# Reordering the start of the window groups in a deformable-convolution and expert kernel

## The chip, the cores and the metric

The kernel runs on the eight cores of one Trainium2 chip. Each core takes one image of the batch of eight; no core talks to another, and all run the same program. The metric is the device time of the slowest core in microseconds, the median of the runs.

## The reference

The input x has the shape (8, 64, 16, 16). One block is computed, in two residual steps.

First the channels are normalised at every position, and a deformable convolution is added to x. Two 3 x 3 convolutions give, for each of 8 channel groups and 9 taps, an offset (row and column) and a logit; the logits go through a softmax over the 9 taps. Each tap samples its group's 8 channels at its fractional position with bilinear weights (zero outside the image), the sample is scaled by the softmax share, and `out = einsum('bgnkhw,bgkhw,ognk->bohw', samp, attn, wt)` plus a bias gives 64 channels.

Then each of the 256 tokens of an image is normalised over its 64 channels and goes through a mixture of 16 experts: the two largest of 16 gate probabilities, made to sum to one, weigh the experts' `silu(x w1) * (x w2)` times `w3`. The result is added to the tokens.

## The kernel before, in words

The 256 tokens of an image are two tiles (0 and 1) of 128 partitions. For a tile the convolution gives 72 positions (9 taps by 8 groups), for rows, columns and logits. A bilinear sample is written as a product of hats: the row hat max(0, 1 - |row - r|) over the 4 rows of a window, and the column hat max(0, 1 - |col - c|) over the 16 columns. The five windows of an image start three rows apart; the products are made for all five, and the right one is picked afterwards.

The 18 units (2 tiles by 9 taps) are worked in nine groups of two units. A group n goes through five steps:

- its weights are built, `build(n)`: row factor times column hat, 128 x 1024 elements. VectorE builds groups 0 and 1, GpSimd groups 2 to 8. It needs the group's row weights and column hats.
- TensorE transposes them: group 0 and 1 by units, `transposes(u)` with u = 0 to 3 (L989), the others in halves, `split_transposes(n)` (L1002).
- ScalarE copies the result out of PSUM: `evacuate(u)` (L814) for units 0 to 3, `evacuate_group(n)` (L807) in two instructions for the others. A later transposition into the same bank waits for this.
- TensorE multiplies by the windows, `window_products(n)` (L1021, 32 products).
- VectorE picks the window, `pick(n)` (L582 to L591).

There is no planner: every engine has a list written out by hand, worked strictly in order, and semaphores between them. What the lists hold around the change:

TensorE: after the convolutions of tile 1 and a few products on zeros (`keep_warm`, L924) come transposes 0 and 1, four more products on zeros, the products of group 0, transposes 2 and 3 (group 1); then in turns the split transposes of group n + 1 and the products of group n.

VectorE: for tile 0 `beyond`, `count`, `trow` (L498, L502, L507: which window a row position lies in and the distance to it), the softmax steps `amax`, `ash`, `asum`, `arec`, `ashare` (L540 to L556), and `row_weights` 0 to 2 (L527, row hat times share); between them the builds of group 0 (in halves) and group 1 (L289). Then the same row work for tile 1 (chunk "c" and `soft(1, ...)`), `row_weights(3)`, which every unit of tile 1 needs, and the picks.

ScalarE: row hats in two passes (`row_weights`, L796 and L798), column hats in two passes (`abs_columns` L841 and `hat_columns` L849), the softmax's exponential (L789), the copies of the windows (`copy_windows`, L858, two instructions) and of tile 1's column positions (`copy_centres`, L864), and the evacuations. A tile's columns are worked in three parts: for tile 0 taps 0 and 1, 2 to 5, 6 to 8; for tile 1 taps 0 to 2, 3 to 5, 6 to 8. Groups 1 and 2 need part 1 of tile 0, group 3 and the first unit of group 4 part 2; group 4's second unit and group 5 need part 0 of tile 1, group 6 part 1, group 7 in part and group 8 part 2. Parts 1 and 2 of tile 1 stand in the loop behind the evacuations of groups 3 and 4:

```python
            for n in range(1, GROUPS):
                if n + 1 < GROUPS:
...
                        evacuate_group(n + 1)
                if n in (2, 3):
                    abs_columns(1, n - 1)
                    hat_columns(1, n - 1)
```

GpSimd: the column distances that those hats start from (`col_distances(tile, part)`, L364), one chunk of row distances, and the builds of groups 2 to 8. `abs_columns` of a part waits for its distances.

SyncE issues the loads at the start and the two stores at the end; all loads but the small ones have landed by the time of the groups, and none is moved.

Of the kernel before, what the change touches and what calls it, by code (L numbers as in the profile page):

```python
# [49 lines left out]
EXPERT_STEPS = tuple((0, QUAD * q, QUAD) for q in range(QUADS)) + ((1, 0, 4), (1, 4, 4), (1, 8, 4), (1, 12, 2), (1, 14, 2))  # L50
WHOLE = {0: (0, 1, 2, 3), 1: (4, 5)}

WARM = (20, 2, 4, 4)
WGT_BUFS = 4
EVAC_BUFS = 4
SPLIT_GROUP = 2
# [41 lines left out]
def block_kernel(nc, x_tokens, w_pos, w_xl, positions, small, w_out, gate, gate_bias, w1, w2, w3, out):  # L98
    with ExitStack() as ctx:
# [43 lines left out]
        beyond = sb("beyond", [P, TILES, SAMPLES, WINS - 1])  # L143
# [164 lines left out]
        def group_units(n):  # L308
            return (2 * n, 2 * n + 1)
# [21 lines left out]
        def _(pool):  # L331
# [26 lines left out]
            def col_distances(j, part):  # L358

                lo, hi = COL_PARTS[j][part]  # L360
                shape = [P, hi - lo, W]
                pool.wait_ge(s_px, j + 1)
                follow(P, s_dcol, len(COL_PARTS[0]) * j + part)
                nc.gpsimd.tensor_tensor(  # L364
                    hcol[:, SAMPLES * j + lo:SAMPLES * j + hi, :], px[:, j, lo:hi].unsqueeze(2).broadcast_to(shape),
                    col_no.unsqueeze(1).broadcast_to(shape), ALU.subtract).then_inc(s_dcol, 1)

            def build(n):
                wait_build(pool, n, group_units(n))
                follow(P, s_wgt[n], 1)  # L370
                build_weights(nc.gpsimd, n, group_units(n)).then_inc(s_wgt[n], 1)
# [31 lines left out]
            row_distances(POOL_CHUNK)  # L403
            col_distances(0, 2)
            col_distances(1, 0)
            col_distances(1, 1)
            build(2)
            build(3)
            build(4)
            col_distances(1, 2)  # L410
            build(5)
            build(6)
            first_shares()
            build(7)
# [41 lines left out]
        def _(dve):  # L456
# [31 lines left out]
            def rows(c, step):  # L488

                j, lo, hi = CHUNKS[c]  # L490
                done = s_rows[c]
                pos = banks[:, POS_BANKS[j], lo:hi]
                trow = banks[:, POS_BANKS[j], TROW_COLS][:, lo:hi]
                if step == "beyond":
                    dve.wait_ge(s_pos, j + 1)
                    dve.wait_ge(s_cst, 16)
                    shape = [P, hi - lo, WINS - 1]
                    nc.vector.tensor_tensor(beyond[:, j, lo:hi], pos.unsqueeze(2).broadcast_to(shape),  # L498
                                            first_row.unsqueeze(1).broadcast_to(shape), ALU.is_ge).then_inc(done, 1)
                if step == "count":  # L500
                    dve.wait_ge(done, ROWS_OF["beyond"])
                    nc.vector.tensor_reduce(wcount[:, j, lo:hi], beyond[:, j, lo:hi], AX.X, ALU.add).then_inc(done, 1)  # L502
                if step == "trow":
                    dve.wait_ge(done, ROWS_OF["count"])
                    if c == POOL_CHUNK:
                        trow = trow_b[:]
                    nc.vector.scalar_tensor_tensor(trow, wcount[:, j, lo:hi], -float(STEP), pos, ALU.mult,  # L507
                                                   ALU.add).then_inc(done, 1)
                shape = [P, hi - lo, ROWS]
                if step == "drow":  # L510
                    dve.wait_ge(done, ROWS_OF["trow"])
                    nc.vector.tensor_tensor(hrow[:, j, lo:hi], trow.unsqueeze(2).broadcast_to(shape),
                                            row_no.unsqueeze(1).broadcast_to(shape), ALU.subtract).then_inc(done, 1)
            def row_weights(piece):

                first, last = WROW_PIECES[piece]
                j = first // KK
                lo, hi = G * (first - KK * j), G * (last - KK * j)
                c = "a" if piece == 0 else "b" if j == 0 else "c"
                dve.wait_ge(s_rows[c], ROWS_OF["hrow"])  # L520
                if piece == 0:
                    dve.wait_ge(s_aexp, 1)
                    share = aexp[0]
                else:
                    dve.wait_ge(s_soft[j], SOFT["ashare"])
                    share = ashare
                nc.vector.scalar_tensor_tensor(  # L527
                    row_factors(first, last), hrow[:, j, lo:hi], 1.0,
                    share.rearrange("p k g -> p (k g)")[:, lo:hi].unsqueeze(2).broadcast_to([P, hi - lo, ROWS]),
                    ALU.mult, ALU.mult).then_inc(s_wrow, 1)  # L530

            def soft(j, step):

                done = s_soft[j]
                logits = banks[:, XL_BANKS[j], SAMPLES:XL].rearrange("p (k g) -> p k g", g=G)
                if step == "amax":
                    dve.wait_ge(s_xl, j + 1)
                    if j == 1:
                        dve.wait_ge(s_px, 2)
                    nc.vector.tensor_reduce(amax[:, j], logits.rearrange("p k g -> p g k"), AX.X, ALU.max).then_inc(done, 1)  # L540
                if step == "ash":
                    dve.wait_ge(done, SOFT["amax"])
                    nc.vector.tensor_tensor(ash[:, j], logits, amax[:, j].unsqueeze(1).broadcast_to([P, KK, G]),
                                            ALU.subtract).then_inc(done, 1)
                if step == "asum":
                    dve.wait_ge(s_aexp, j + 1)
                    nc.vector.tensor_reduce(asum[:, j], aexp[j].rearrange("p k g -> p g k"), AX.X,
                                            ALU.add).then_inc(done, 1)
                if step == "arec":
                    dve.wait_ge(done, SOFT["asum"])  # L550
                    nc.vector.reciprocal(arec[:, j], asum[:, j]).then_inc(done, 1)
                if step == "ashare":
                    dve.wait_ge(done, SOFT["arec"])
                    if j == 1:
                        dve.wait_ge(s_wrow, 3)
                    nc.vector.tensor_tensor(ashare, aexp[j], arec[:, j].unsqueeze(1).broadcast_to([P, KK, G]),  # L556
                                            ALU.mult).then_inc(done, 1)
# [10 lines left out]
            def build(n, units):  # L568
                wait_build(dve, n, units)
                build_weights(nc.vector, n, units).then_inc(s_wgt[n], 1)  # L570
# [92 lines left out]
            row_weights(0)  # L663
            build(0, (0,))
            build(0, (1,))
            for step in ("asum", "arec", "ashare"):
                soft(0, step)
            row_weights(1)
            row_weights(2)
            build(1, group_units(1))  # L670
            soft(1, "amax")
            rows("c", "beyond")
            soft(1, "ash")
            for step in ("count", "trow"):
                rows("c", step)
            soft(1, "asum")
            rows("c", "drow")
            soft(1, "arec")
            soft(1, "ashare")
            row_weights(3)  # L680
            pick(0)
            for n in range(1, 7):
                pick(n)
            for step in ("x1", "stats", "moments", "eps", "y"):
# [88 lines left out]
        def _(act):  # L773
# [69 lines left out]
            def hat_columns(j, part):  # L843

                lo, hi = COL_PARTS[j][part]
                n = len(COL_PARTS[0]) * j + part + 1
                cols = hcol[:, SAMPLES * j + lo:SAMPLES * j + hi, :]
                act.wait_ge(s_abscol, n)
                nc.scalar.activation(cols, cols, ACT.Relu, bias=1.0, scale=-1.0).then_inc(s_hcol, 1)  # L849
# [17 lines left out]
            abs_columns(0, 0)  # L867
            exponentials(0)
            hat_columns(0, 0)
            copy_windows()  # L870
            abs_columns(0, 1)
            copy_centres()
            row_weights("b")
            evacuate(0)
            hat_columns(0, 1)
            evacuate(1)
            abs_columns(0, 2)
            hat_columns(0, 2)
            evacuate(2)
            exponentials(1)  # L880
            abs_columns(1, 0)
            evacuate(3)
            row_weights("c")
            hat_columns(1, 0)
            for n in range(1, GROUPS):
# [34 lines left out]
        def _(pe):  # L920
# [184 lines left out]
            transposes(1)  # L1105
            keep_warm(WARM[3])
            for n in range(GROUPS):
                if 0 < n < SPLIT_GROUP - 1:
                    transposes(2 * n + 2)
                    transposes(2 * n + 3)  # L1110
                elif SPLIT_GROUP - 1 <= n < GROUPS - 1:
                    split_transposes(n + 1)
                window_products(n)
                if n == 0:
                    transposes(2)
                    transposes(3)
                if n == 5:
                    tail_transposes(0)
                    tail_last(0)
                if n == 6:  # L1120
                    tail_conv(0)
                if n == 8:
                    y_transpose(0)
# [71 lines left out]
```

## Time and profile before

| what | us |
|---|---|
| median of three runs | 56.78 (56.65 to 57.69) |
| profiled execution | 57.02 |
| spans of its cores | 53.9 to 54.8 |
| span of the slowest core, whose trace is read | 54.8 |
| TensorE busy | 46.7 (86%) |
| VectorE, ScalarE, GpSimd busy | 38.6, 28.4, 28.9 |

The share of busy time is a mean over stages; which engine sets the pace changes from stage to stage. In a timeline, times count from the first instruction of the core. A matmul's end is modelled, and a few matmul records can be missing. The cores start their work some tenths of a microsecond apart and then show the same steps. "L289" is line 289 of the kernel.

### The profile page before, as it was taken

The numbers are of one execution on the slowest core, as the hardware profiler recorded it, in microseconds if no ns is written. First come the engines' busy times: TensorE is split into PE (matmuls) and PEld (weight loads), VectorE is DVE, ScalarE is ACT, GpSimd is POOL, SyncE is SP. The second block draws the span as 40 slices with busy tenths as digits, with TensorE's granted clock in tenths as the row PEclk, the third lists the DMA queues.
The fourth block names the chain that finished last, engine by engine and source line by source line (L and its number), as shares of the span: only waits on it lengthen the run. The fifth ranks groups of instructions, "written<-read, shape, count | busy, mean of one in ns | idle before, by whom it ended". The sixth has DMA issues, their size and how long they took to land.

```text
span 54.6 us, 2156 instructions; the slowest of 8 cores (53.9 to 54.8 us)
## 1 busy us (share of the span) xinstructions
PE 46.7 (86%) x864; PEld 40.0 (73%) x864; DVE 38.6 (71%) x141; ACT 28.4 (52%) x61; POOL 28.9 (53%) x44
## 2 busy tenths in 40 slices
PE   2996799998871989999999999799999999999500
PEld 1674599986661968988979989597788989878300
DVE  3853659794896685854762767869979689979760
ACT  0350406799959939997649070898141442142200
POOL 4309501979899199999996012021040781387400
PEclk9999999999999999999999999999999999999999
DMA  0696029998800000000000000000000000001001
GB/s 0 100 168 176 27 54 264 210 231 216 311 6 0 6 12 0 0 0 12 0 0 12 0 6 0 0 12 0 0 0 6 12 0 0 0 0 24 0 0 24
DMA packets 1553, 2.58 MB, mean 47 GB/s; under 512 B 772, under 2 KB 1160, under 8 KB 1416
## 3 DMA queue, kind: packets, MB, share of 16 engines
q1 hardware_dynamic: 1248, 2.07, 15.9%
q10 hardware_dynamic: 296, 0.39, 3.5%
q8 instruction: 6, 0.10, 0.8%
q14 instruction: 3, 0.02, 0.1%
HBM read 2.39 MB, written 0.07 MB: 45 GB/s over the span
## 4 chain that ended last, share of the span: by engine, by line
PE 54%; ACT 17%; DVE 11%; issue 9%; POOL 3%; DVEq 0%; POOLq 0%
PE banks L1021 16%; PE banks L1084 15%; PE banks L1002 8%; PE banks L1099 6%; ACT silu L908 3%; ACT wgt_t L814 3%; ACT hcol L849 3%; PE banks L1054 3%; DVE wgt L289 2%; ACT hcol L841 2%; ACT wgt_t L807 2%; PE banks L951 2%; DVE partial L728 2%; DVE hid L697 1%; POOL rstd L352 1%
## 5 line engine op out<-in xcount | busy, mean ns | idle before, releaser
L289 POOL TENSOR_TENSOR wgt<-wrow,hcol 128x1024 f32<-128x1024 f32 x7 | 13.4, 1927 | 1.4 <-DVE wrow L527 1.3
L1021 PE MATMUL banks<-win,wgt_t 128*64 128x80 f32 x288 | 12.2, 236 | 0.4 <-ACT wgt_t L814 0.3
L1021 PEld LDWEIGHTS banks<-win,wgt_t 128*64 128x64 f32 x288 | 10.6, 137 | 1.4 <-issue 0.5
L908 ACT ACTIVATE silu<-banks 128x512 f32<-128x512 f32 (+1 forms) x9 | 5.0, 550 | 8.9 <-PE banks L1084 8.1
L1084 PE MATMUL banks<-y_ch,w12s 64*128 64x128 f32 x128 | 9.4, 284 | 0.0
L807 ACT ACTIVATE wgt_t<-banks 128x512 f32<-128x512 f32 x14 | 7.6, 593 | 3.2 <-PE banks L1002 3.2
L1084 PEld LDWEIGHTS banks<-y_ch,w12s 64*128 64x128 f32 x128 | 7.9, 187 | 0.4
L697 DVE TENSOR_TENSOR hid<-silu,banks 128x512 f32<-128x512 f32 (+1 forms) x9 | 5.6, 626 | 1.6 <-ACT silu L908 1.4
L924 PE MATMUL banks<-warm 128*128 128x256 bf16 x30 | 5.5, 348 | 1.1 <-DVE warm L457 1.1
L582 DVE COPY_PREDICATED banks<-beyond,banks 128x256 f32<-128x256 uint32 x9 | 3.8, 426 | 3.6 <-PE banks L1021 3.6
L1002 PE MATMUL banks<-ident,wgt 64*128 64x64 f32 x112 | 5.0, 227 | 1.6 <-ACT wgt_t L814 1.4
L1099 PE MATMUL banks<-w3s,hid 128*64 128x64 f32 x128 | 5.7, 229 | 0.6 <-DVE hid L697 0.6
L364 POOL TENSOR_TENSOR hcol<-px,cst 128x384 f32<-128x384 f32 (+1 forms) x5 | 4.4, 884 | 3.5 <-DVE px L566 3.2
L1002 PEld LDWEIGHTS banks<-ident,wgt 64*128 64x128 f32 x112 | 4.2, 139 | 2.6 <-issue 2.2
L1099 PEld LDWEIGHTS banks<-w3s,hid 128*64 128x64 f32 x128 | 4.5, 137 | 2.0 <-DVE hid L697 1.4
L924 PEld LDWEIGHTS banks<-warm 128*128 128x128 bf16 x30 | 3.6, 127 | 2.3 <-DVE warm L457 1.1
L423 POOL TENSOR_TENSOR total<-total,scaled 128x256 f32<-128x256 f32 x4 | 2.9, 728 | 4.0 <-DVE disp L652 2.0
L385 POOL TENSOR_TENSOR rstd<-var_eps,minus_half 128x1 f32<-128x1 f32 x2 | 1.1, 552 | 6.3 <-DVE var_eps L609 6.3
L591 DVE COPY_PREDICATED samp<-beyond,banks 128x128 f32<-128x128 uint32 x9 | 2.7, 303 | 0.9
L841 ACT ACTIVATE hcol<-hcol 128x384 f32<-128x384 f32 (+2 forms) x6 | 3.1, 523 | 0.2 <-DVE hcol L564 0.2
L849 ACT ACTIVATE hcol<-hcol 128x384 f32<-128x384 f32 (+2 forms) x6 | 3.1, 516 | 0.1
L289 DVE TENSOR_TENSOR wgt<-banks,hcol 128x512 f32<-128x512 f32 (+1 forms) x3 | 2.5, 866 | 0.8 <-ACT hcol L849 0.7
(111 smaller groups left out, 72.4 us busy)
## 6 DMA issues: line engine op xcount, KB each, us to landing
w12s<-in_w SPq DMA_DIRECT2D x2, 512.0 KB, 6.3
w3s<-in_w SPq DMA_DIRECT2D x1, 512.0 KB, 8.9
wxl<-in_w_xl ACTq DMA_DIRECT2D x1, 360.0 KB, 4.3
wp<-in_w_pos SPq DMA_DIRECT2D x1, 180.0 KB, 3.4
wo<-in_w_out SPq DMA_DIRECT2D x1, 160.0 KB, 6.8
x_tok<-in_x SPq DMA_DIRECT2D x1, 64.0 KB, 2.6
out_tokens<-result SPq DMA_DIRECT2D x2, 32.0 KB, 1.5
cst<-in_small ACTq DMA_DIRECT2D x1, 20.0 KB, 2.8
```

The costliest lines, as they stand in the source:

```text
L289: return eng.tensor_tensor(wgt[n % WGT_BUFS][:, lo:hi], row_factors(units[0], units[-1] + 1).unsqueeze(3).broadcast_to(shape), hcol[:, s, ...
L364: nc.gpsimd.tensor_tensor(hcol[:, SAMPLES * j + lo:SAMPLES * j + hi, :], px[:, j, lo:hi].unsqueeze(2).broadcast_to(shape), col_no.unsqueez ...
L697: nc.vector.tensor_tensor(hid[q % 2][:, 0:width], silu[q % 2][:, 0:width], banks[:, H2_BANK + q % 2, 0:width], ALU.mult).then_inc(s_hid, 1)
L807: nc.scalar.activation(wgt_t[:, first:first + 2, :, tokens], banks[:, TR_BANK + h, :] .rearrange("p (u a t) -> p u a t", u=2, a=PAIRS), AC ...
L841: nc.scalar.activation(cols, cols, ACT.Abs).then_inc(s_abscol, 1)
L849: nc.scalar.activation(cols, cols, ACT.Relu, bias=1.0, scale=-1.0).then_inc(s_hcol, 1)
L908: nc.scalar.activation(silu[q % 2][:, 0:width], banks[:, H1_BANK + q % 2, 0:width], ACT.Silu).then_inc(s_silu, 1)
L924: nc.tensor.matmul(banks[:, MM_BANK, 0:2 * P], warm[:, 0:P], warm[:, 0:2 * P], start=True, stop=True)
L1002: last = nc.tensor.transpose(banks[:, TR_BANK + h, col:col + C], wgt[n % WGT_BUFS][tokens, g:g + 2] .rearrange("p g r w -> p (g r w)"), id ...
L1021: last = nc.tensor.matmul(slots[half, :, 0:CW], wgt_t[:, u % EVAC_BUFS, a, half], win[:, a], start=True, stop=True)
L1084: last = nc.tensor.matmul(banks[:, bank + q % 2, P * i:P * (i + 1)], w12[rows, first + i, :], y_ch[rows, j], start=True, stop=True)
L1099: last = nc.tensor.matmul(banks[half, EO_BANK + q % 2, C * i:C * (i + 1)], hid[q % 2][:, tokens], w3s[:, first + i, :], start=True, stop=True)
```

## The change

Nothing is computed differently; the lists of four engines are put in another order, and four products on zeros are added.

- TensorE: transposes 2 and 3 (group 1) come ahead of the products of group 0 instead of after them; eight products on zeros ahead of them instead of four.
- VectorE: tile 1's `beyond`, `amax`, `ash` and `count` move ahead of the build of group 1; `row_weights(3)` moves behind `pick(0)`.
- ScalarE: the column hats of part 1 of tile 0 move ahead of the evacuations of group 0, the window copies behind them; tile 1's exponential moves ahead of group 1's evacuations; these come one straight after the other, and the last column hat of tile 0 and the absolute values of tile 1 follow them.
- GpSimd: the second column distances of tile 1 move behind the build of group 3, the third behind the build of group 5.

```diff
-WARM = (20, 2, 4, 4)
+WARM = (20, 2, 4, 8)
...
             col_distances(1, 0)
-            col_distances(1, 1)
             build(2)
             build(3)
+            col_distances(1, 1)
             build(4)
+            build(5)
             col_distances(1, 2)
-            build(5)
             build(6)
...
             row_weights(0)
             build(0, (0,))
             build(0, (1,))
-            for step in ("asum", "arec", "ashare"):
-                soft(0, step)
+            soft(0, "asum")
+            rows("c", "beyond")
+            soft(0, "arec")
+            soft(0, "ashare")
+            soft(1, "amax")
             row_weights(1)
             row_weights(2)
+            soft(1, "ash")
+            rows("c", "count")
             build(1, group_units(1))
-            soft(1, "amax")
-            rows("c", "beyond")
-            soft(1, "ash")
-            for step in ("count", "trow"):
-                rows("c", step)
+            rows("c", "trow")
             soft(1, "asum")
             rows("c", "drow")
             soft(1, "arec")
             soft(1, "ashare")
+            pick(0)
             row_weights(3)
-            pick(0)
...
             hat_columns(0, 0)
+            abs_columns(0, 1)
+            row_weights("b")
+            copy_centres()
+            hat_columns(0, 1)
+            evacuate(0)
+            evacuate(1)
             copy_windows()
-            abs_columns(0, 1)
-            copy_centres()
-            row_weights("b")
-            evacuate(0)
-            hat_columns(0, 1)
-            evacuate(1)
             abs_columns(0, 2)
+            exponentials(1)
+            evacuate(2)
+            evacuate(3)
             hat_columns(0, 2)
-            evacuate(2)
-            exponentials(1)
             abs_columns(1, 0)
-            evacuate(3)
             row_weights("c")
             hat_columns(1, 0)
...
             for n in range(GROUPS):
-                if 0 < n < SPLIT_GROUP - 1:
+                if n < SPLIT_GROUP - 1:
                     transposes(2 * n + 2)
                     transposes(2 * n + 3)
...
                 window_products(n)
-                if n == 0:
-                    transposes(2)
-                    transposes(3)
```

## Rows read from the trace of the kernel before

**Rows 1.** Chain of waits, slowest core: start us, duration us, what held the end.
```profile
19.92 0.71 PE banks L1002 x16
...
25.86 0.71 PE banks L1002 x16
```

**Rows 2.** Timeline of TensorE: start us, duration us, instruction, in brackets idle time before.
```profile
12.60 0.60 PE L924 MATMUL banks<-warm 128*128 128x256 bf16 x4
...
15.24 1.09 PE L989 MATMUL banks<-ident,wgt 128*128 128x128 f32 x8
17.73 0.71 PE L1002 MATMUL banks<-ident,wgt 64*128 64x64 f32 x16 [1.39 <-ACT wgt_t L814]
```

**Rows 3.** Timeline of VectorE around the build of group 1 (L289).
```profile
11.87 0.22 DVE L547 TENSOR_REDUCE asum<-banks 128x8 f32<-128x72 f32 x1
12.13 0.20 DVE L551 RECIPROCAL arec<-asum 128x8 f32<-128x8 f32 x1
12.37 0.24 DVE L556 TENSOR_TENSOR banks<-banks,arec 128x72 f32<-128x72 f32 x1
12.86 0.23 DVE L527 SCALAR_TENSOR_TENSOR banks<-hrow,banks 128x64 f32<-128x64 f32 x1 [0.25 <-ACT hrow L798]
12.99 0.31 DVE L527 SCALAR_TENSOR_TENSOR wrow<-hrow,banks 128x160 f32<-128x160 f32 x1
13.96 1.23 DVE L289 TENSOR_TENSOR wgt<-banks,hcol 128x1024 f32<-128x1024 f32 x1 [0.65 <-ACT hcol L849]
15.10 0.22 DVE L540 TENSOR_REDUCE amax<-banks 128x8 f32<-128x72 f32 x1
15.24 0.45 DVE L498 TENSOR_TENSOR beyond<-banks,cst 128x288 f32<-128x288 f32 x1
15.61 0.22 DVE L543 TENSOR_TENSOR ash<-banks,amax 128x72 f32<-128x72 f32 x1
15.75 0.44 DVE L502 TENSOR_REDUCE wcount<-beyond 128x72 f32<-128x288 f32 x1
```

**Rows 4.** Timeline of ScalarE up to the evacuation of group 2.
```profile
10.59 0.62 ACT L858 ACTIVATE win<-banks 64x160 f32<-64x160 f32 x2
...
11.89 0.23 ACT L864 ACTIVATE px<-banks 128x72 f32<-128x72 f32 x1
...
14.76 0.52 ACT L849 ACTIVATE hcol<-hcol 128x384 f32<-128x384 f32 x1
15.94 0.60 ACT L814 ACTIVATE wgt_t<-banks 128x512 f32<-128x512 f32 x1 [0.65 <-PE banks L989]
...
16.58 0.51 ACT L841 ACTIVATE hcol<-hcol 128x384 f32<-128x384 f32 x1
17.00 0.59 ACT L814 ACTIVATE wgt_t<-banks 128x512 f32<-128x512 f32 x1
17.47 0.44 ACT L796 ACTIVATE hrow<-hrow 128x288 f32<-128x288 f32 x1
...
18.71 1.07 ACT L807 ACTIVATE wgt_t<-banks 128x512 f32<-128x512 f32 x2
```

**Rows 5.** Timeline of GpSimd: builds (L289) and column distances (L364).
```profile
14.00 3.81 POOL L289 TENSOR_TENSOR wgt<-wrow,hcol 128x1024 f32<-128x1024 f32 x2 [0.16 <-ACT hcol L849]
19.10 1.93 POOL L289 TENSOR_TENSOR wgt<-wrow,hcol 128x1024 f32<-128x1024 f32 x1 [1.29 <-DVE wrow L527]
20.98 0.84 POOL L364 TENSOR_TENSOR hcol<-px,cst 128x384 f32<-128x384 f32 x1
21.78 3.82 POOL L289 TENSOR_TENSOR wgt<-wrow,hcol 128x1024 f32<-128x1024 f32 x2
```

**Rows 6.** Timeline of ScalarE: the third column part of tile 1, then group 5.
```profile
23.62 0.53 ACT L841 ACTIVATE hcol<-hcol 128x384 f32<-128x384 f32 x1
...
24.63 1.08 ACT L807 ACTIVATE wgt_t<-banks 128x512 f32<-128x512 f32 x2
```

**Rows 7.** Busy time by stretch, TensorE first, its granted clock, DMA share, GB/s.
```profile
16.33:17.73 1.40, 0.01 (x2) 0.03 (x2) 1.07 (x5) 1.40 (x5) 1.40 (x1) 1.00 0.01 0
```

## The prediction

> **What bounds the kernel now.** I read the chain of waits first, then each engine's timeline around the change. In the chain [rows 1] the reader is to see that from 19.92 us on the steps of the nine window groups belong to TensorE alone: a group's split transposes and the products of the group before follow each other every 1.98 us, three turns from 19.92 to 25.86 without a gap. Ahead of 19.92 TensorE is not the bound. Its timeline [rows 2] shows the transposes of group 1 at 15.24 and then 1.39 us of idle time until 17.73, ended by ScalarE's evacuation. So what the change touches (10 to 20 us) pays if the first split transposes come earlier and if GpSimd and ScalarE can hold the 1.98 us afterwards. On these two there is little room: GpSimd builds groups 2 to 8, and group 5's weights end at about 23.7 (the first of the pair that starts at 21.78, [rows 5]) and are used at 23.88, one turn before 25.86.
>
> All sums are made on the slowest core's execution, 57.02 us with a span of 54.8, so 2.2 us lie around the span. The median of the three runs is 56.78, 0.24 lower; I add the difference to the median. The mark for a real change is 2% of it, 1.14 us, about what a measurement of this kernel can tell from none.
>
> **VectorE: when group 1's weights are ready.** An instruction's start here is the predecessor's start plus a step shorter than its duration, unless it needs the predecessor's result; the steps are differences of starts in [rows 3]. From the sum at 11.87 (unchanged): tile 1's comparison at 12.01 (step 0.14, as from 15.10 to 15.24); reciprocal at 12.38 (0.37, as 15.24 to 15.61); share at 12.62 (0.24); maximum at 12.77 (0.15, one of its size); first row weights at 12.91, because they need the share's 0.24 us and 0.04 to hand over; the second at 13.03 (0.13); tile 1's subtraction at 13.26 (0.23, its 0.31 less the usual overlap of 0.08); count at 13.40 (0.14); group 1's build at 13.76 (0.36), against 13.96. So the two stands of VectorE (0.25 and 0.65 us, [rows 3]) are filled with row work and the build is 0.20 us earlier, no more. What it waited for is there: ScalarE's column hat ended just before 13.96 and now has no evacuation (0.47, [rows 4]) ahead of it, so it is done by 13.4 at the latest. The copied centres that the maximum needs came at 11.89 and took 0.23; ahead of them the two window copies (0.62) go and two row passes come (0.82: from 17.47 to 18.71 less 0.42 for the hat in it, as from 16.58 to 17.00), so they are there at about 12.3, before 12.77 [rows 4]. The build ends at 14.99 (1.23).
>
> The rows put the overlap at about 0.08 us an instruction. The Trainium skill, "Perfetto Trace Analysis", section "Optimizing Scalar/DVE Operations", gives about 60 ns on SBUF and 125 ns on PSUM as the half that overlaps the next instruction; by the larger figure the build would start some 0.2 us earlier, an estimate from that page, and the sum would be about 0.2 smaller.
>
> **TensorE.** Four more warm-up products (0.15 each, 0.60 for four at 12.60 [rows 2]) end at 13.80, in the wait for the build: nothing. Their cover is 1.2 us deep. Group 1's transposes go at 15.04, 0.05 after the build; the products of group 0 follow instead of preceding, about 15.9 to 17.2; group 2's split transposes could go at 17.2, 0.5 us earlier than 17.73. The waits added to group 0's products (the window copies, now behind both evacuations) are over by about 14.4: centres at 12.1, then a hat of 0.6, two evacuations of 0.47 and the copies' 0.62 [rows 4].
>
> **ScalarE: what eats that half microsecond.** The first evacuation of group 1 starts 0.70 after the transposes (15.24 to 15.94): 15.74. The second follows 0.47 later, at 16.21 (an evacuation's step, 17.00 to 17.47; its transposes end at 15.04 + 1.09 = 16.13). Then, in the new order, the last column hat of tile 0 at 16.68 (0.47), tile 1's absolute values at 17.10 (0.42, as 16.58 to 17.00), its two row passes at 17.52 (0.42), its first hat and group 2's evacuation at 18.76 (1.24, as 17.47 to 18.71), all from [rows 4]. That evacuation was at 18.71. The exponential has left this stretch, a hat of 0.42 has come in, and ScalarE now stands about a microsecond ahead of 15.74 where it used to do that hat (14.76). Group 3's split transposes wait for that evacuation (1.07, and the 0.14 seen from its end at 19.78 to 19.92): 19.97 against 19.92. The half microsecond is gone here; +0.05.
>
> **GpSimd: what is late next.** Group 3 (taps 6 and 7) needs the last column hat of tile 0. It was there at 15.28 and comes now at 16.68 + 0.52 = 17.20. A build whose hat comes last started 0.17 after it (14.00, idle 0.16 [rows 5]; 0.2 after row weights): 17.37. Before, the second build of that pair began at 15.88. From there GpSimd has no wait, and its list is in [rows 5]: build 1.88, tile 1's second column distances 0.80 (now here), build 4 from 20.05 to 21.98, build 5 from 21.93 to 23.86, and only then the third column distances, from 23.81 to 24.65. They ended at 21.82 before. Removed is the 1.29 us that build 4 stood for row weights [rows 5]: tile 1's row passes end about 18.5, the row weights, moved behind group 0's selection on VectorE (17.3 to 18.6), are done by 19.1, ahead of 20.05. Builds 4 and 5 come just in time for TensorE at about 22.0 and 23.95.
>
> **The step that decides.** ScalarE's list has the third absolute values of tile 1 ahead of group 5's evacuation. They now wait for 24.65, with that evacuation queued behind them, and TensorE behind the evacuation. Start 24.69; 1.01 for values and hat (23.62 to 24.63 [rows 6]); evacuation at 25.70, 1.08 long; group 6's split transposes 0.14 later at 26.92, against 25.86 [rows 1]. Sum: **+1.06 us**. Build 6 (24.61 to 26.54) is ready 0.38 ahead of that, where it was 0.26 ahead before (25.60, [rows 5]); GpSimd's list behind it is unchanged, so builds 7 and 8 have no less room than they had, and what comes after follows TensorE's products as before. All eight cores run the same list.
>
> Bounds: without the hand-over of 0.17 to GpSimd it is +0.9; if each of five hand-overs on this path costs the 0.22 seen once between VectorE and GpSimd rather than 0.04 to 0.14, it is about +1.5. I take the rows nearest in kind.
>
> **Rivals.**
> (a) TensorE's earlier start carries: 17.2 for 17.73 is kept to the end, 56.78 - 0.50 = 56.28. For it: the largest idle time of TensorE [rows 2] goes. Against: ScalarE's list, which has no gap from 15.74 to 18.76, and group 3's late hat. Chance 0.07.
> (b) ScalarE evens it out and GpSimd's lateness does not reach TensorE: +0.05, 56.83. It needs group 5's evacuation not to stand behind the column values, or the hat early enough; the order in the code speaks against both. Chance 0.10.
> (c) Slower: the row work on VectorE does not overlap, for example because comparison, maximum and count read other banks and wait in turn. With full durations the nine instructions ahead of the build take 2.53 us instead of 1.89 (0.22 + 0.45 + 0.20 + 0.24 + 0.22 + 0.23 + 0.31 + 0.22 + 0.44, [rows 3]); the build starts at 14.40, everything behind it on this path moves by 0.64, and the time is 58.48. It decides from a start after 13.84 on, where +1.06 becomes 1.14. For it: the sum has only short steps. Against: the same instructions do overlap from 15.10 to 15.75. Chance 0.15.
> (d) TensorE's clock falls in one of the new idle times (1.2 us before 15.04, 0.8 before 19.97, 1.0 before 26.92). One turn at 1.2 instead of 2.4 GHz would cost another 1.98: 59.82. Against it: the idle stretch of 1.40 us between 16.33 and 17.73 has a granted clock of 1.00, the 2.4 GHz level [rows 7], and no new one is longer. Chance 0.04. The Trainium skill, "TensorE: Matmul & The Clock Gate", Part 1, says that the clock is throttled by default and that activity releases it; by that rule alone rival (d) would weigh more, and the row decides.
>
> **How the numbers follow.** The forecast has 0.64: 56.78 + 1.06 = 57.84, rounded to 57.8, its own range 57.5 to 58.3 (a tenth or two on each of the hand-overs and VectorE's steps). The mark of 2% is 57.92, so 0.27 of the 0.64 lies above. Slower: 0.27 + 0.14 of (c) + 0.04 of (d) = 0.45. Faster by over 2% means under 55.64, which not even (a) gives: 0.05 for a gain that I don't see. The rest, 0.50, is within 2%. The range reaches from (b) to (c), 56.8 to 58.5; (a), (d) and half of (c) are left out, under 0.2.
>
> **What would show it.** Group 1's build on VectorE at 13.7 to 13.8; its transposes 0.05 behind; group 3's split transposes at 20.0; GpSimd waiting for a column hat until 17.4, and no more for row weights; ScalarE idle about 0.9 us ahead of the third absolute values of tile 1 at 24.7; TensorE idle near 26 until 26.9. Wrong if ScalarE has no such stand, or if group 6's transposes come before 26.3.

## The result and the profile after

| | us |
|---|---|
| median before, with the changed kernel | 56.77 |
| median of the changed kernel (four runs, 57.71 to 57.79) | 57.73 |
| profiled execution of the changed kernel, span of its slowest core | 57.79, 56.0 |

The ratio is 1.0167 with a 95% interval of 1.0122 to 1.0212: slower by 0.96 us, clear of no change and close to the mark of 2%. In some executions one die runs at a lower clock for a while; the ratios here and below and the medians of the experiments leave these executions out, and one kernel (hat back, weights first) was timed twice for that reason.

In the rows of after, lines from the middle of VectorE's list on have a number higher by one (L1003 for L1002). The slowest core is another one, and it starts tile 0's softmax sum on VectorE at 11.93 instead of 11.87 [rows 3]; 0.06 is to be taken off when a time of after is held against one of before.

The timeline of VectorE in the changed kernel, around group 1's build (start, duration, instruction, idle time before):

```profile
12.07 0.45 DVE L498 TENSOR_TENSOR beyond<-banks,cst 128x288 f32<-128x288 f32 x1
...
13.00 0.23 DVE L527 SCALAR_TENSOR_TENSOR banks<-hrow,banks 128x64 f32<-128x64 f32 x1
...
13.51 0.44 DVE L502 TENSOR_REDUCE wcount<-beyond 128x72 f32<-128x288 f32 x1
13.87 1.21 DVE L289 TENSOR_TENSOR wgt<-banks,hcol 128x1024 f32<-128x1024 f32 x1
```

The two stands (idle times) of [rows 3] are gone and no bracket is left. The build starts at 13.81 on the scale of before: four more instructions ahead of it, and still 0.15 us earlier.

TensorE's timeline in the changed kernel:

```profile
12.65 1.04 PE L925 MATMUL banks<-warm 128*128 128x256 bf16 x8
15.14 1.09 PE L990 MATMUL banks<-ident,wgt 128*128 128x128 f32 x8 [1.46 <-DVE wgt L289]
...
17.42 0.71 PE L1003 MATMUL banks<-ident,wgt 64*128 64x64 f32 x16
18.06 1.33 PE L1022 MATMUL banks<-win,wgt_t 128*64 128x80 f32 x32
20.08 0.71 PE L1003 MATMUL banks<-ident,wgt 64*128 64x64 f32 x16 [0.69 <-ACT wgt_t L808]
...
22.17 0.71 PE L1003 MATMUL banks<-ident,wgt 64*128 64x64 f32 x16
...
24.16 0.71 PE L1003 MATMUL banks<-ident,wgt 64*128 64x64 f32 x16
...
27.03 0.71 PE L1003 MATMUL banks<-ident,wgt 64*128 64x64 f32 x16 [0.91 <-ACT wgt_t L808]
```

Group 2's split transposes are 0.37 us earlier than in [rows 2] (17.36 for 17.73), group 3's 0.10 later than in [rows 1], and group 6's 1.11 later (26.97 for 25.86). The idle time of 1.39 that ended in [rows 2] has become 1.46 ahead of the transposes, 0.69 ahead of group 3 and 0.91 ahead of group 6.

GpSimd's timeline, and then ScalarE's:

```profile
13.68 1.93 POOL L289 TENSOR_TENSOR wgt<-wrow,hcol 128x1024 f32<-128x1024 f32 x1 [0.49 <-DVE wrow L527]
17.50 1.93 POOL L289 TENSOR_TENSOR wgt<-wrow,hcol 128x1024 f32<-128x1024 f32 x1 [1.89 <-ACT hcol L850]
19.39 0.84 POOL L364 TENSOR_TENSOR hcol<-px,cst 128x384 f32<-128x384 f32 x1
20.18 3.82 POOL L289 TENSOR_TENSOR wgt<-wrow,hcol 128x1024 f32<-128x1024 f32 x2
23.96 0.84 POOL L364 TENSOR_TENSOR hcol<-px,cst 128x384 f32<-128x384 f32 x1
```

```profile
15.83 1.09 ACT L815 ACTIVATE wgt_t<-banks 128x512 f32<-128x512 f32 x2 [0.90 <-PE banks L990]
16.80 0.53 ACT L850 ACTIVATE hcol<-hcol 128x384 f32<-128x384 f32 x1
...
18.87 1.06 ACT L808 ACTIVATE wgt_t<-banks 128x512 f32<-128x512 f32 x2
...
24.84 0.53 ACT L842 ACTIVATE hcol<-hcol 128x384 f32<-128x384 f32 x1 [0.82 <-POOL hcol L364]
25.39 0.53 ACT L850 ACTIVATE hcol<-hcol 128x384 f32<-128x384 f32 x1
25.82 1.07 ACT L808 ACTIVATE wgt_t<-banks 128x512 f32<-128x512 f32 x2
```

Build 4's 1.29 us behind row weights [rows 5] have gone, and build 3 waits 1.89 us for the last column hat of tile 0, which ScalarE starts at 16.80 where it had it at 14.76 [rows 4]. The third column distances come at 23.96 for 20.98 [rows 5]; ScalarE stands 0.82 us for them with group 5's evacuation behind (25.82 for 24.63, [rows 6]). The chain of waits of after runs over just these steps into group 6:

```profile
23.96 0.85 POOL hcol L364
24.81 0.02 issue
24.84 0.54 ACT hcol L842
...
26.30 0.60 ACT wgt_t L808
26.90 0.14 issue
27.03 0.71 PE banks L1003 x16
```

### The profile page after: what moved, and what is told of

Its sections match the earlier page's. It is cut to its first block, busy times and chain, and to the rows that moved or that the text cites. A ratio compares the mean times of both kernels' runs of the same rounds, so it can differ in the third digit from the quotient of the medians.

```text
span 56.0 us, 2164 instructions; the slowest of 8 cores (55.1 to 56.0 us)
## 1 busy us (share of the span) xinstructions
PE 47.3 (84%) x868; PEld 40.4 (72%) x868; DVE 38.3 (68%) x141; ACT 28.4 (51%) x61; POOL 28.9 (52%) x44
## 4 chain that ended last, share of the span: by engine, by line
PE 42%; DVE 15%; issue 14%; POOL 13%; ACT 11%; POOLq 0%; DVEq 0%
PE banks L1085 14%; PE banks L1022 9%; POOL wgt L289 8%; PE banks L1100 6%; PE banks L1003 4%; DVE wgt L289 3%; ACT silu L909 3%; PE banks L1055 2%; ACT wgt_t L815 2%; DVE beyond L498 2%; ACT wgt_t L808 2%; POOL hcol L364 2%; PE banks L952 2%; DVE wcount L502 2%; DVE partial L729 1%
## 5 line engine op out<-in xcount | busy, mean ns | idle before, releaser
L289 POOL TENSOR_TENSOR wgt<-wrow,hcol 128x1024 f32<-128x1024 f32 x7 | 13.4, 1932 | 2.4 <-ACT hcol L850 1.9
L925 PE MATMUL banks<-warm 128*128 128x256 bf16 x34 | 6.5, 359 | 1.1 <-DVE warm L457 1.1
L1003 PE MATMUL banks<-ident,wgt 64*128 64x64 f32 x112 | 5.0, 228 | 1.7 <-ACT wgt_t L808 1.6
L364 POOL TENSOR_TENSOR hcol<-px,cst 128x384 f32<-128x384 f32 (+1 forms) x5 | 4.4, 883 | 3.6 <-DVE px L566 3.2
L1003 PEld LDWEIGHTS banks<-ident,wgt 64*128 64x128 f32 x112 | 4.1, 139 | 2.6 <-POOL wgt L289 2.1
L925 PEld LDWEIGHTS banks<-warm 128*128 128x128 bf16 x34 | 4.2, 128 | 2.5 <-DVE warm L457 1.1
L990 PE MATMUL banks<-ident,wgt 128*128 128x128 f32 x16 | 2.1, 276 | 1.5 <-DVE wgt L289 1.5
```

The source lines that it names most:

```text
L289: return eng.tensor_tensor(wgt[n % WGT_BUFS][:, lo:hi], row_factors(units[0], units[-1] + 1).unsqueeze(3).broadcast_to(shape), hcol[:, s, ...
L364: nc.gpsimd.tensor_tensor(hcol[:, SAMPLES * j + lo:SAMPLES * j + hi, :], px[:, j, lo:hi].unsqueeze(2).broadcast_to(shape), col_no.unsqueez ...
L925: nc.tensor.matmul(banks[:, MM_BANK, 0:2 * P], warm[:, 0:P], warm[:, 0:2 * P], start=True, stop=True)
L1003: last = nc.tensor.transpose(banks[:, TR_BANK + h, col:col + C], wgt[n % WGT_BUFS][tokens, g:g + 2] .rearrange("p g r w -> p (g r w)"), id ...
```

## The experiments

Theory: the last column hat of tile 0, late on ScalarE, makes GpSimd's builds late, and the third column distances behind build 5 hand this to TensorE over ScalarE's queue. Rivals: GpSimd's new order alone; ScalarE's queue alone; TensorE's new order. The steps can be read to a few hundredths when starts are counted from VectorE's softmax sum of tile 0 (L547), which nothing of the change precedes. Starts of split transposes, counted so on each profile's slowest core:

| kernel | group 2 | group 3 | group 5 | group 6 | ratio to before |
|---|---|---|---|---|---|
| before | 5.86 | 8.05 | 12.01 | 13.99 | 1 |
| changed | 5.49 | 8.15 | 12.23 | 15.10 | 1.0167 |
| third columns early | 5.49 | 8.15 | 12.92 | 14.90 | 1.0149 |
| hat back | 5.49 | 7.74 | 11.69 | 14.38 | 1.0024 |
| group 5 first | 5.50 | 8.15 | 12.23 | 14.82 | 1.0133 |
| transposes alone | 5.85 | 8.04 | 12.00 | 13.98 | 0.9957 |
| hat back, weights first | 5.50 | 7.75 | 11.71 | 13.78 | 0.9950 |
| all four | 5.50 | 7.48 | 11.44 | 13.62 | 0.9866 |
| build first | 5.07 | 7.73 | 11.80 | 14.68 | 1.0090 |
| four warm-up products | 6.51 | 8.90 | 12.87 | 15.39 | 1.0253 |

**Third columns early.**

```diff
             build(4)
-            build(5)
             col_distances(1, 2)
+            build(5)
             build(6)
```

> The changed kernel with GpSimd's third column distances of tile 1 back ahead of build 5. Forecast's chain: ScalarE no longer stands before the third absolute values, but builds 5 and 6 each end as late as the 0.8 us of distances make them, because build 3 still starts at 17.5; build 6 ends at 26.7 and group 6's split transposes come at 26.85 instead of 27.03: 57.55 us, 0.2 under the changed kernel. Rival 'GpSimd's order alone': the order of before is back, so nearly all of the 0.96 us returns: 56.8.

Measured: 57.56 us, 1.0149 (1.0128 to 1.0171). TensorE's row for group 5:

```profile
25.05 0.71 PE L1003 MATMUL banks<-ident,wgt 64*128 64x64 f32 x16 [0.72 <-POOL wgt L289]
```

ScalarE no longer stands, but build 5 is later by the distances that now precede it, and TensorE waits for it. So the order of GpSimd's list is not the cause by itself: as long as build 3 starts at 17.5, putting the distances first only moves the wait from group 6 to group 5.

**Hat back.**

```diff
             abs_columns(0, 2)
+            hat_columns(0, 2)
             exponentials(1)
             evacuate(2)
             evacuate(3)
-            hat_columns(0, 2)
             abs_columns(1, 0)
```

> The changed kernel with ScalarE's last column hat of tile 0 back ahead of group 1's evacuations. Forecast's chain: build 3 starts at about 15.6 instead of 17.5; build 4 is then held by the row weights of tile 1 (behind the first selection on VectorE, ready 19.25) until 19.4; third column distances end at 24.0, group 6's split transposes at 26.3 instead of 27.03: 57.0 us. Rival 'ScalarE's queue alone' (third absolute values behind build 5 cost wherever build 3 starts): no change, 57.7. If only the hat counted and nothing were late next: 56.4.

Measured: 57.06 us, 1.0024 (0.9962 to 1.0087). GpSimd's builds 4 and 5, and ScalarE's third absolute values:

```profile
19.57 3.82 POOL L289 TENSOR_TENSOR wgt<-wrow,hcol 128x1024 f32<-128x1024 f32 x2 [1.17 <-DVE wrow L527]
```

```profile
24.23 0.53 ACT L842 ACTIVATE hcol<-hcol 128x384 f32<-128x384 f32 x1 [0.64 <-POOL hcol L364]
```

One instruction moved gives back 0.72 us at group 6 and makes group 3 0.41 earlier. ScalarE still stands: the next thing late is what the expectation named, build 4 behind the row weights that the change put behind group 0's selection.

**Group 5 first.**

```diff
-                if n in (2, 3):
-                    abs_columns(1, n - 1)
-                    hat_columns(1, n - 1)
+                if n in (2, 4):
+                    abs_columns(1, n // 2)
+                    hat_columns(1, n // 2)
```

> The changed kernel with the third absolute values and hat of tile 1 moved behind group 5's evacuation on ScalarE, so that the evacuation waits for nobody. Forecast's chain: the stand of 0.82 us goes, and the next thing late is build 6, which ends at 26.7: group 6's split transposes at 26.75 instead of 27.03, 57.45 us. Rival 'ScalarE's queue alone': the whole loss returns, 56.8.

Measured: 57.43 us, 1.0133 (1.0107 to 1.0159). TensorE's row for group 6:

```profile
26.73 0.71 PE L1003 MATMUL banks<-ident,wgt 64*128 64x64 f32 x16 [0.62 <-POOL wgt L289]
```

The queue was the last link, 0.28 us of the 1.11. Without it TensorE waits for build 6 itself.

**Transposes alone.** The kernel before with TensorE's part of the change: its three edits of the lists of transposes and `WARM = (20, 2, 4, 8)`.

> The kernel before with TensorE's part of the change alone: group 1's transposes ahead of group 0's products, eight warm-up products. Forecast: the transposes stay at 15.24 (the build sets them), the products of group 0 move behind them to 16.1 and end at 17.4, still before the evacuation at 17.6 lets group 2 go: 56.8 us, no change. Rival 'the later products of group 0 cost': the first selection or group 2 is later by up to 0.5: 57.3.

Measured: 56.56 us, 0.9957 (0.9933 to 0.9981). No step of the groups moves by more than 0.01 us, as expected: the evacuations still set group 2. The interval, though, does not reach 1, and the expected 56.8 is missed by 0.2 us that I don't find between the softmax sum and the end of the groups.

**Hat back, weights first.** The edit of "hat back", and

```diff
-            pick(0)
             row_weights(3)
+            pick(0)
```

> The changed kernel with the last column hat of tile 0 back ahead of group 1's evacuations, and tile 1's row weights ahead of the first selection on VectorE again. Forecast's chain: build 4 starts 0.7 us earlier than with the hat alone (18.8 instead of 19.6), the third column distances end by 23.4 and ScalarE's stand shrinks to under 0.1; group 6's split transposes 0.6 earlier than with the hat alone, 0.2 earlier than in the kernel before: 56.6 us. Rival 'the hat was the whole loss': no difference to the kernel with the hat alone, 57.06.

The second timing:

> The changed kernel with the last column hat of tile 0 ahead of group 1's evacuations and tile 1's row weights ahead of the first selection, timed again: half of the runs of the first timing were disturbed. Forecast's chain as before: group 6's split transposes 0.6 earlier than with the hat alone and 0.2 earlier than in the kernel before: 56.5 us. Rival 'the hat was the whole loss': 57.06.

Measured, ten runs: 56.42 us, 0.9950 (0.9922 to 0.9978). GpSimd's row for builds 4 and 5:

```profile
18.83 3.82 POOL L289 TENSOR_TENSOR wgt<-wrow,hcol 128x1024 f32<-128x1024 f32 x2 [0.55 <-DVE wrow L527]
```

The wait for row weights halves, build 4 is 0.60 us earlier when counted from the sum (6.93 for 7.53), and group 6 is 0.60 earlier than with the hat alone and 0.21 earlier than before. So the hat was not the whole loss; the row weights behind the selection were the second part. The new orders of GpSimd's and TensorE's lists are still those of the change in this kernel, and the loss is gone: neither of them causes it by itself.

**All four.** On top of these two edits the third column distances ahead of build 5 (as in "third columns early") and tile 1's absolute values in ScalarE's stand:

```diff
             abs_columns(0, 2)
+            hat_columns(0, 2)
             exponentials(1)
+            abs_columns(1, 0)
             evacuate(2)
             evacuate(3)
-            hat_columns(0, 2)
-            abs_columns(1, 0)
             row_weights("c")
```

> As the kernel with hat and row weights put back, and two things more: the third column distances ahead of build 5 again, and tile 1's first absolute values in ScalarE's stand ahead of group 1's evacuations. Forecast's chain: ScalarE frees group 3's transposes 0.6 us earlier than in the kernel before, the first group whose split transposes follow the products without idle time is group 3, GpSimd keeps up (build 5 ends at 22.9 for 23.2): group 6's split transposes at 25.2 against 25.86, 56.15 us. Rival 'GpSimd's builds bound the groups anyway': as with the weights first, 56.6, or as before, 56.8.

Measured: 56.02 us, 0.9866 (0.9808 to 0.9924). It beats both kernels, the one before by less than the mark of 2%. TensorE on one of the cores (core 2):

```profile
17.35 0.71 PE L1003 MATMUL banks<-ident,wgt 64*128 64x64 f32 x16
...
19.33 0.72 PE L1003 MATMUL banks<-ident,wgt 64*128 64x64 f32 x16
...
25.27 0.71 PE L1003 MATMUL banks<-ident,wgt 64*128 64x64 f32 x16
```

From group 2 to group 6 these are four turns of 1.98 us without a wait. Group 6 is 0.57 us earlier than before, where 0.66 was expected. The slowest core had one turn of 2.18, for a reason that no run shows (the 13.62 of the table); on the seven others group 6 starts at 13.41 or 13.42.

**Build first.**

```diff
+            build(1, group_units(1))
             soft(1, "ash")
             rows("c", "count")
-            build(1, group_units(1))
             rows("c", "trow")
```

> The changed kernel with group 1's build on VectorE ahead of tile 1's subtraction and count instead of behind them. If the loss hangs on the chain from that build (transposes, two evacuations, the hat, builds 3 to 5, third distances, group 5's evacuation), the build starts 0.5 us earlier (13.4 instead of 13.87) and everything on the chain moves with it: group 6's split transposes at 26.55 instead of 27.03, 57.25 us. Rival 'ScalarE's list or GpSimd's rate sets the time, not the build': no change, 57.7.

Measured: 57.27 us, 1.0090 (1.0047 to 1.0132). VectorE's build and TensorE's row for group 6:

```profile
13.10 1.23 DVE L289 TENSOR_TENSOR wgt<-banks,hcol 128x1024 f32<-128x1024 f32 x1
```

```profile
26.27 0.71 PE L1003 MATMUL banks<-ident,wgt 64*128 64x64 f32 x16 [0.91 <-ACT wgt_t L808]
```

Counted from the sum, the build starts at 1.51 instead of 1.94 (0.43 earlier), and groups 2, 3, 5 and 6 move by 0.42 or 0.43. So in the changed kernel's order the whole chain hangs from that one build.

**Four warm-up products.** The changed kernel with `WARM = (20, 2, 4, 4)`.

> The changed kernel with four warm-up products ahead of group 1's transposes instead of eight. They stand in the wait for the build: 57.7 us, no change, TensorE idle for 2.0 us instead of 1.5 ahead of the transposes. Rival 'the idle time costs the clock': a granted clock under 1.00 behind that idle time and a longer turn of the groups than 1.98 us.

It took 58.45 us, and the expectation fell: on seven of eight cores the granted clock dropped behind the idle time. So it was timed.

> The changed kernel with four warm-up products instead of eight, timed. If the idle time of 1.9 us ahead of group 1's transposes lets the clock fall on some cores, as the first look had it on seven of eight, these cores show a granted clock of about 0.5 for 3 to 4 us behind it and the slowest core sets 58.2 to 58.5 us, 0.5 to 0.8 over the changed kernel's 57.73. If that look was an accident: 57.7 with a clock of 1.00 in that stretch.

Measured: 58.13 us, 1.0253 (1.0180 to 1.0325), 0.4 us over the changed kernel and a little under the 58.2 that was expected at least; in its profile the clock dropped on four of eight cores. The intervals of the two kernels overlap slightly, but all four runs lie above all four of the changed kernel. TensorE busy time and granted clock (the first column after POOL) of a core with the drop (core 2), its products of group 0, and the same stretch of a core without it (core 4):

```profile
12.00:14.50 2.50, 1.02 (x10) 0.71 (x8) 2.46 (x9) 2.45 (x8) 1.88 (x2) 1.00 0.96 285
14.50:16.50 2.00, 1.58 (x18) 1.42 (x20) 1.36 (x6) 1.09 (x4) 0.89 (x1) 0.89 0.09 12
16.50:18.50 2.00, 2.00 (x34) 1.83 (x32) 0.18 (x1) 1.97 (x6) 1.22 (x1) 0.50 0.00 0
```

```profile
14.92 1.09 PE L990 MATMUL banks<-ident,wgt 128*128 128x128 f32 x8 [1.89 <-DVE wgt L289]
15.94 2.34 PE L1022 MATMUL banks<-win,wgt_t 128*64 128x80 f32 x32
```

```profile
16.50:18.50 2.00, 2.00 (x52) 1.74 (x48) 1.57 (x5) 1.97 (x6) 1.86 (x1) 1.00 0.03 8
```

Both cores had stood idle for 1.9 us. On the one the transposes behind the idle time still took their 1.09 us; then the clock was at 0.50, the 1.2 GHz level, when the products of group 0 ran, and these took 2.34 us instead of 1.33; on the other it stayed at 2.4 GHz. On the core with the drop group 3 comes 0.75 later than in the changed kernel, group 6 only 0.29 (15.39 for 15.10), since TensorE would have waited for ScalarE there anyway. On the three other cores with the drop group 6 is 0.41 to 0.53 later; on the four without it, it starts at 15.10 or 15.11, so the four products more cost nothing.

Taking them out does two things at once: less work ahead of the idle time, and a longer idle time (1.9 us for 1.46). No run separates the two. In "transposes alone", behind eight products, 1.6 us of idle time ahead of the same transposes left the clock at 1.00 on all eight cores.

## Why the prediction was near, and where it missed

The forecast was +1.06 us and 57.8; group 6 moved by 1.11, the time by 0.96.

- VectorE: the build of group 1 at 13.76, measured 13.81. Rival (c), full durations, would have had 14.40; it is out. By the larger figure of the Trainium skill, "Perfetto Trace Analysis", "Optimizing Scalar/DVE Operations", it would have started about 0.2 earlier than the forecast; the trace agrees with the 0.08 of the rows instead (the build 0.36 behind the count's start, for a duration of 0.44).
- ScalarE: group 2's evacuation at 18.76, measured 18.81; group 3's transposes at 19.97, measured 20.02. The half microsecond went where the forecast had it, though TensorE's room was smaller than it said: 0.37 us at group 2 instead of 0.5, because the products of group 0 start 1.02 behind the transposes (15.14 to 16.16), where the sum had about 0.9.
- GpSimd: build 3 at 17.37, measured 17.44; third distances at 23.81, measured 23.90. Builds 4 and 5 were said to come just in time; group 4's turn was 2.09 instead of 1.98 long, so build 4 was 0.1 late. "No more for row weights" holds for build 4; build 2, which could now start earlier (13.62 for 14.00), waits 0.49 for its own.
- The deciding step: ScalarE's stand was said to be 0.9, measured 0.82; group 6 at 26.92, measured 26.97. "Group 5 first" removed this link and "build first" moved the whole chain. (b) is out.
- Rival (a) needed ScalarE and GpSimd to keep up. They didn't here, but a gain of its size exists at the steps: with four instructions in other places ("all four") TensorE's earlier start is kept, 0.57 us at group 6 on seven of eight cores.
- The step that missed: the four extra warm-up products were costed at nothing, as if nothing hung on them. They add no time, but without them the clock falls on part of the cores and the kernel is 0.4 us slower still. The argument against rival (d) was one idle stretch of 1.40 us at a clock of 1.00 [rows 7] and that no new one is longer. The new one is 1.46, not 1.2, since the eight products took 1.04 us and not 0.15 each; without the four added ones it is 1.9, and there the row no longer decides. So that the clock held was in part luck: the forecast had not counted on these products for it. The Trainium skill, "TensorE: Matmul & The Clock Gate", Part 1, has the clock released by activity; by that rule the products were worth a term, and the runs agree with it (0.50 on four and on seven of eight cores without them).
- What stays open: the time moved 0.15 us less than group 6 did, and the steps of "transposes alone" did not move while its time fell by 0.2. Every kernel of the table but the one with four warm-up products lies a little below what its steps at group 6 give. The traces place most of it around the span. From the softmax sum to the last instruction the eight cores take 42.9 to 43.0 us before and in "transposes alone", and 44.0 to 44.1 in the changed kernel, 1.1 more, as group 6 says. But the time exceeds the run's longest span by 1.9 us before (median of the runs timed beside the experiments), and by 1.8 in the changed kernel and in "transposes alone". What shortens that part no run shows.

## What to carry to other kernels

When four in-order lists are re-sorted to fill one engine's idle time, follow the instruction that was sent to the back: here one 0.5 us hat, put behind two evacuations, waited for work it did not need, and its consumer, GpSimd, had no slack. The delay then passed through every queue that had something unrelated behind the late instruction; cutting the last such link alone gave back a quarter of the loss (0.28 of 1.11), putting the first instruction back gave two thirds (0.72). Starts counted from a common event ahead of the change separate such steps to 0.05 us (the eight cores of the kernel before agree to 0.02 at group 6), where the intervals of the times reach 0.1 to 0.4 us to either side over four to ten runs.

## What the runs showed that I had not expected

Whether TensorE's clock falls behind an idle stretch of 1.9 us differs from core to core in the same execution: four cores of eight in one profile, seven in another, with the same work ahead of it. It fell 0.1 to 1.1 us after TensorE had begun again, not within the idle time. In the timed executions of that kernel three to seven cores have a mean granted clock of 0.97 or less over the span; in those of the other kernels that the ratios use, no core is below 0.98. After 1.46 us of idle time behind eight warm-up products the stretch around the group transposes of the changed kernel keeps 1.00:

```profile
13.70:15.10 1.40, 0.00 (x0) 0.00 (x0) 1.40 (x3) 1.18 (x5) 1.40 (x1) 1.00 0.91 314
15.10:16.20 1.10, 1.06 (x10) 0.90 (x10) 0.98 (x5) 0.37 (x1) 0.51 (x1) 1.00 0.05 5
```
